# A wait four transfers back in place of two, in a mixture-of-experts kernel's row scatter

**Trace summary.** One profiled execution on the slowest core, in us unless ns is written; L12 is line 12 of the kernel. 1 busy time (PEld: TensorE's weight loads), 2 busy tenths in 40 slices (PEclk: granted clock), 3 DMA queues, 4 the chain that ended last, 5 costly groups with the idle time before them and its releaser, 6 DMA issues.

```text
span 495.5 us, 9251 instructions
## 1 busy us (share of the span) xinstructions
PE 430.9 (87%) x2565; PEld 351.7 (71%) x2574; DVE 327.8 (66%) x1411; ACT 275.1 (56%) x629; POOL 270.5 (55%) x326
## 2 busy tenths in 40 slices
PE   4985999999999999969989999956999998999820
PEld 4665676776767686749759989944999997889410
DVE  6698898989898989916563255811322327885877
ACT  4562575757767676535535656422455453566762
POOL 4000045655556555566566777667777777767600
PEclk9998999999999999959999999995999998999985
DMA  7882001111111111266416655536766669967353
GB/s 229 277 317 87 1 26 48 49 42 37 42 50 50 38 41 42 84 189 214 143 49 204 191 162 186 179 115 178 248 189 204 200 184 390 322 193 234 150 212 127
DMA packets 41556, 73.37 MB, mean 148 GB/s; under 512 B 8771, under 2 KB 23622, under 8 KB 40486
## 3 DMA queue, kind: packets, MB, share of 16 engines
q1 hardware_dynamic: 32870, 54.07, 34.6%
q0 software_dynamic: 8640, 18.76, 10.4%
HBM read 45.41 MB, written 27.39 MB: 147 GB/s over the span
## 4 chain that ended last, share of the span: by engine, by line
PE 39%; DMA 18%; POOL 16%; issue 12%; DVE 11%; SPq 2%; ACT 1%; POOLq 0%; DVEq 0%
DMA slots_dram<-u_rows,slot_i 14%; POOL slots_dram L628 13%; PE bank_p L888 10%; PE bank_g L888 9%; PE bank_h L898 9%; PE bank_t L877 2%; POOL routed_dram L638 2%; PE bank_g L742 2%; PE bank_h L850 2%; DMA u_rows<-routed_dram 2%; PE bank_h L742 1%; DMA pair_rows<-routed_dram 1%; DMA xn<-slots_dram 1%; DVE keep L1783 1%; DVE keep L1314 1%
## 5 line engine op out<-in xcount | busy, mean ns | idle before, releaser
L628 POOL DMA_INDIRECT slots_dram<-u_rows,slot_i x128 | 124.7, 974 | 143.3 <-DMA slots_dram<-u_rows,slot_i 65.2
L888 PE MATMUL bank_p<-xbT,wgu_slots 128*128 128x256 f32 x284 | 75.8, 391 | 3.1 <-DVE hid_s L1280 3.1
L898 PEld LDWEIGHTS bank_h<-wdn,hid_s 128*128 128x128 f32 x568 | 74.8, 193 | 4.5 <-issue 0.9
L888 PE MATMUL bank_g<-xbT,wgu_slots 128*128 128x256 f32 x284 | 75.2, 388 | 1.7 <-issue 1.5
L898 PE MATMUL bank_h<-wdn,hid_s 128*128 x568 | 75.4, 277 | 0.6 <-issue 0.6
L888 PEld LDWEIGHTS bank_p<-xbT,wgu_slots 128*128 128x128 f32 x284 | 55.3, 195 | 12.1 <-DVE hid_s L1280 4.3
L1280 DVE TENSOR_TENSOR hid_s<-act_s,bank_p 128x512 f32<-128x512 f32 x36 | 24.7, 686 | 55.3 <-PE bank_p L888 38.4
L888 PEld LDWEIGHTS bank_g<-xbT,wgu_slots 128*128 128x128 f32 x284 | 49.8, 196 | 6.1 <-issue 2.1
L1280 DVE TENSOR_TENSOR hid_s<-q_e,bank_p 128x512 f32<-128x512 f32 x35 | 23.9, 683 | 41.5 <-PE bank_p L888 39.5
L638 POOL DMA_INDIRECT routed_dram<-pk,yi x40 | 40.2, 1004 | 14.0 <-issue 9.4
L638 POOL DMA_INDIRECT routed_dram<-pqT,yi x38 | 37.2, 978 | 11.6 <-issue 10.1
(11 more groups left out here) (313 smaller groups left out, 905.2 us busy)
## 6 DMA issues: line engine op xcount, KB each, us to landing
wgu_slots<-wgu_dram SPq DMA_DIRECT2D x71, 256.0 KB
xn<-slots_dram SPq DMA_DIRECT2D x36, 144.0 KB, 2.5
v<-slots_dram SPq DMA_DIRECT2D x35, 144.0 KB
keep<-in_L_attn_x SPq DMA_DIRECT2D x8, 512.0 KB, 3.8
pair_rows<-routed_dram SPq DMA_DIRECT2D x4, 1024.0 KB, 6.9
out_dram<-keep SPq DMA_DIRECT2D x7, 512.0 KB, 2.6
wgu_dram<-keep SPq DMA_DIRECT2D x2, 1024.0 KB, 6.3
slots_dram<-u_rows,slot_i POOLq DMA_INDIRECT x128, 2.4
```

Of the source, the lines that this page charges most:

```text
L628: g.indirect_dma_start(slots_dram, bass.IndirectOffsetOnAxis(ap=slot_i[par][:, c * NT + t:c * NT + t + 1], axis=0), u_row[par][:, t, :], N ...
L888: last = mm(bank[i % 2][:, c * W:(c + 1) * W], w_unit(i)[:, which * INTER + c * P:which * INTER + (c + 1) * P], xbT[:, i % XDEEP, :], star ...
L898: last = mm(bank[:, t * E:(t + 1) * E], hid[:, i % XDEEP, c * W + t * P:c * W + (t + 1) * P], wdn[:, ds(e, 1), c * E:(c + 1) * E].rearrang ...
```

**Starting point.**

- time, median of 3 runs: 496.92 us (495.4 to 497.06)
- the profiled execution's own time: 497.2 us
- its span: 495.5 us
- mean granted TensorE clock: 0.955
- TensorE busy: 430.9 us (87%)
- VectorE busy: 327.8 us (66%)
- GpSimd busy: 270.5 us (55%)
- chain that ended last, transfers into the slots table: DMA 14%, GpSimd 13%
- the 128 transfers into the slots table: GpSimd busy, idle before them: 124.7 us, 143.3 us
- of that idle time, until a landing of such a transfer: 65.2 us

**Computes.**

```python
h  = x + layernorm(attention(layernorm(x)))            # linear attention, 16 heads
xn = layernorm(h)                                      # u, the input of the experts
xf = xn.reshape(-1, 128)                               # 8192 tokens
p  = softmax((layernorm(xf) * ln_scale + ln_bias) @ gate_w.T)
tk_probs, tk_idx = top_k(p, 2);  tk_probs /= sum(tk_probs) + 1e-5
out = swiglu(xf, sWg, sWu, sWd)                        # shared expert
for e in range(8):
    out += w[:, e:e+1] * swiglu(xf, Wg[e], Wu[e], Wd[e])   # w: tk_probs of expert e, else 0
return h + layernorm(out)
```

**Change tried.** One constant is 4 in place of 2. It is used in one place, in batches of number `FIRST` = 5 and above; there are 4 `LANES`, so a transfer and the one four in front of it have the same semaphore.

```diff
 FIRST = 5
-WINDOW = 2
+WINDOW = 4
```

**Effect.** New time over old: 0.9849, so faster.

The changed kernel takes 488.55 us (median of 9 runs, 486.76 to 489.62), the kernel before 496.21 us (10 runs, 494.27 to 498.02). The ratio is 0.9849, with a 95% interval of 0.9827 to 0.987: 7.7 us faster. The profiled execution has a span of 486.3 us and a granted TensorE clock of 0.968.

The account below looks back on a forecast made before the run. TensorE's second half was taken to wait for rows GpSimd scatters. The last batch starting 3.6 us earlier and losing 4.8 gives 8.4, less about half a us, plus up to 1 us from faster first products: 488.5 us, range 485.8 to 492.5.

Parts of the forecast that it names:

- the last landing sets the pause of TensorE: Second half: row loads start when the last batch's last transfer lands, 333.65 us; TensorE waits 7.55 us more for products.
- free pace: GpSimd's scatters in the last three batches: 0.96 + 0.30 = 1.26 us per transfer without landing waits; 15 steps, 19.0 us.
- the sixth batch gives nothing: Sixth batch's end: no gain, because the seventh starts at 241.25 us when VectorE releases it.
- the seventh batch loses 5.6 us: Seventh batch, 24.55 us long, shortens by 5.6; output scatters behind it end near 302.0 us, last batch starts 3.6 earlier.
- the last batch loses 4.8 us: Last batch's scatters, 23.8 us before, shorten by 4.8 us without the landing waits.
- half a microsecond for slower landings: Scatters with four in flight: slower landings take back about half a us of the 8.4 us gain.
- the first products of the new rows start near 333.3 us: TensorE after its first 32 units: products on newly loaded rows start near 333.3 us, 341.20 before; everything behind moves along.
- the shorter pause spares the slow first products: TensorE's first products after the pause, 1.91 us for four before: may be spared, up to 1 us more gain.

**Why the prediction was right.**

The main cause of the measured 7.7 us: the last batch's last transfer lands about 7.1 us earlier (at 326.56 us in place of 333.65), and the row loads that TensorE stood waiting for start at 327.42 in place of 334.51. The landing comes earlier by two parts that add up: the last batch starts 3.2 us earlier and takes 4.8 us less, while its last transfer took 0.9 us longer to land. The times agree within their noise. With the wider window in the last batch alone the kernel took 492.03 us beside 496.12, with it in the seventh batch alone 493.07, with it in the sixth alone 495.89: 4.1, 3.1 and 0.2 us, 7.4 together, each known to about 1.6 us.

- That the last landing sets the pause of TensorE before the units that are loaded late (32 and up): right. SyncE, which loads their rows, waited 8.7 us for such landings before and 0.4 us after; the 6.76 us pause is gone, and TensorE keeps the lead that it wins there.
- That four steps outlast any landing, so that the free pace of 1.26 us holds: right. Not one transfer in the three batches waits for a landing; the longest that the trace records was 3.6 us against 5.06 us for four steps. With the wait two back, two steps were 2.53 us, and half of the recorded landings of these batches took 3.0 us or more. With the wait three back in all three batches four transfers still waited for a landing, one of them in the last batch (0.67 us), and the kernel took 490.21 us. The Trainium skill, in "DMA: Bandwidth & Descriptors", section "Anatomy of one DMA — SWDGE (gpsimd) path", puts most of a transfer's fixed cost of about 2.0 us down to completion, the write's receipt, and not to setup. The trace agrees as far as it shows: GpSimd is busy 0.96 us with a transfer, and the shortest landing of 128 rows is 2.3 us after its start, so 1.3 us or more of it pass when GpSimd has done its part; how they divide no run here shows.
- That the sixth batch gives nothing: right. With the window widened there alone GpSimd then waits 4.33 us for ScalarE's results, and the seventh batch starts when VectorE has its slots.
- That the seventh batch loses 5.6 us, so that the last batch starts 3.6 us earlier and is then held by its slots: nearly. The seventh lost 5.35 us. The result scatters behind it ended at 303.09 us and not near 302.0, as one of them waited 1.16 us for ScalarE. The last batch started 3.19 us earlier, at 304.39, after a 1.29 us wait for VectorE, whose slots were ready 0.39 us later than in the trace before.
- That the last batch loses 4.8 us: right, 23.8 to 18.97 us. With half a microsecond for slower landings the landing was forecast 7.9 us earlier; it came 7.1 us earlier, because the batch started 0.4 us later than forecast and its last transfer took 3.2 us to land in place of 2.27, 0.9 us more where half a microsecond had been allowed.
- That the first products of the new rows start near 333.3 us: too early, they start at 334.74. Of these 1.4 us, 0.8 are the later landing. The other 0.6 lie between landing and products, 8.18 us in place of 7.55, and here the prediction took TensorE's end of the first 32 units, 330.04 us, as fixed. Those units now end near 333, and the chain that ended last runs through their last unit: it waits 2.65 us in place of 1.54 before its products, and after that pause four products take 1.91 us in place of 1.03. SyncE's load of that unit's weights is issued at 324.58 in place of 323.41, behind eight pad stores whose issue takes 8.80 us in place of 8.03. In the one trace that records when this load lands (the window widened in the seventh batch alone) it landed 2.8 us behind its issue, at 326.56, and the products started at 326.65; in all six traces they start 2.7 to 3.2 us behind the issue. Why the pad stores took longer is open: in the other five traces their issue took 8.03 to 8.27 us.
- That the shorter pause spares the slow first products: right, and of the size forecast. The first products run at 1.03 us for four in place of 1.91, the granted clock from 330 to 345 us is 0.93 in place of 0.67, and the lead grows from 6.46 us at the first new unit to 7.33 at the fourth.

That the measured 488.55 us lies so near the forecast of 488.5 is in part luck: the first products gained 6.5 us and not 7.9, the spared slow products added 0.9, and the forecast started from 496.92 us for the kernel before, which then measured 496.21.

The two spans differ by 9.2 us (495.5 and 486.3), more than the medians. TensorE's lead is 7.33 us up to unit 55 and 9.04 us at the last unit; the rest appears where the result pairs are loaded: from unit 56's products to unit 57's it is 6.47 us before (410.86 to 417.33) and 4.09 us after (403.21 to 407.30). Single executions of the kernel before vary from 494.27 to 498.02 us, so this part is not put down to the change.

**What to carry to other kernels.**

A wait on a landing costs nothing as long as the work between the issue and the wait lasts longer than the slowest landing in that stretch and the short way from a landing to the next start (0.27 us here); measure the landing there, under its own load, and set the distance just above it. Here two steps (2.53 us) were too short, three (3.8 us) almost enough and four (5.06 us) enough. Before counting what a shorter burst brings, ask for each burst what the engine waits for next: here one of three bursts won nothing, one won its time for a burst 40 us later, and only the last won on its own account. And when a pause closes, the work ahead of it becomes the limit, so its end must be looked at as well, not taken from the old trace.

**What the runs showed of the hardware.**

Letting four scatters be under way in place of two did not make landings longer. In the three changed batches, where the two traces record every fourth landing, the median was 3.0 us and the longest 3.9 us before, 2.8 and 3.6 us after, though the DMA engines' busy share from 305 to 330 us rose from 0.51 to 0.60. Four were hardly ever under way at once: with a start every 1.26 us and landings of 2.3 to 3.6 us it is two or three, by our estimate. The eight pad stores, which run beside the last batch, took 8.80 us to issue in place of 8.03, but 8.05 with the window widened in the last batch alone, where the scatters run at the same pace; so this is not put down to the scatters.

TensorE slowed after the pause of 2.65 us ahead of its last unit of the first part: the products behind it took 1.91 us for four in place of 1.03, and from 328.9 to 330.5 us the granted clock was 0.50, which is 1.2 GHz in place of 2.4. In the other five traces the pause at the same place was 1.50 to 1.69 us, and no slow group followed before the next pause: the unit's last 16 products took 1.95 us there, and 2.69 in the kernel after. The length of the pause alone does not decide it. In the kernel before, at 413.59 us, products behind a pause of 1.61 us took 1.96 and 1.91 us at a granted clock of 0.54 and 0.51; in the kernel after a pause of 1.86 us at 425.23 was followed by none that slow.
